# Second softmax: the division by the row sums moved from a scaling pass into the transposing products

**Trace summary.** One profiled execution on the slowest core, in us unless ns is written; L12 is line 12 of the kernel. 1 busy time (PEld: TensorE's weight loads), 2 busy tenths in 40 slices (PEclk: granted clock), 3 DMA queues, 4 the chain that ended last, 5 costly groups with the idle time before them and its releaser, 6 DMA issues.

```text
span 2361.0 us, 57031 instructions
## 1 busy us (share of the span) xinstructions
PE 1992.7 (84%) x15478; PEld 1435.8 (61%) x15478; DVE 1602.6 (68%) x5038; ACT 1497.1 (63%) x6061; POOL 1132.6 (48%) x1611
## 2 busy tenths in 40 slices
PE   2689999999999999999989999999999855887880
PEld 2456666666666666666666666666666535777770
DVE  1356787878888788787777788878888542444443
ACT  0577787777888788787877888878888311222220
POOL 2322445444454445444444445445444334777771
PEclk9789899999999999999999999999999756887775
DMA  7844444444455555544454444444411117544446
GB/s 99 97 69 69 72 73 73 73 73 72 73 79 81 78 81 79 80 73 72 80 92 74 73 73 73 73 72 78 67 33 34 61 20 110 131 129 123 126 109 163
DMA packets 240080, 192.32 MB, mean 81 GB/s; under 512 B 89151, under 2 KB 220368, under 8 KB 239840
## 3 DMA queue, kind: packets, MB, share of 16 engines
q1 hardware_dynamic: 180576, 149.24, 40.0%
q10 hardware_dynamic: 42624, 27.05, 4.6%
q0 software_dynamic: 16640, 13.13, 2.4%
HBM read 170.41 MB, written 21.08 MB: 81 GB/s over the span
## 4 chain that ended last, share of the span: by engine, by line
PE 56%; DVE 15%; DMA 12%; issue 6%; ACT 4%; ACTq 3%; SPq 3%; POOL 1%; DVEq 0%; POOLq 0%
PE ps_o L724 6%; DMA gate_scratch<-combT 5%; PE ps_t L710 4%; PE ps_b L767 4%; PE ps_s L700 4%; DMA gates_b<-gate_scratch 3%; PE ps_o L624 3%; PE ps_b L908 3%; ACTq L1108 2%; PE ps_s L701 2%; PE ps_b L771 2%; DVE hid L1293 2%; PE ps_c L639 2%; PE ps_o L726 2%; PE ps_b L639 2%
## 5 line engine op out<-in xcount | busy, mean ns | idle before, releaser
L496 POOL TENSOR_SCALAR_AFFINE_SELECT e<-e 98x196 f32<-98x196 f32 x512 | 200.9, 392 | 677.3 <-ACT e L985 673.9
L985 ACT ACTIVATE e<-ps_s,nmax 98x196 f32<-98x196 f32 x1024 | 433.3, 442 | 97.0 <-DVE nmax L1202 96.7
L995 ACT ACTIVATE p<-e,rins 98x98 f32<-98x98 f32 (+1 forms) x1024 | 433.3, 448 | 4.3 <-POOL e L496 4.2
L1202 DVE TENSOR_REDUCE nmax<-ps_s 98x2 f32<-98x392 f32 x512 | 272.2, 532 | 63.5 <-PE ps_s L701 62.4
L582 POOL DMA_INDIRECT y_scratch<-yo,dst x264 | 257.0, 973 | 102.2 <-issue 69.8
L504 POOL DMA_INDIRECT rows_scratch<-rows,posi x256 | 255.6, 998 | 95.6 <-issue 90.6
L724 PE MATMUL ps_o<-pt,vt 98*64 98x196 f32 x1024 | 288.7, 365 | 0.0
L1101 ACT ACTIVATE hT<-ps_b 128x128 f32<-128x128 f32 x264 | 73.3, 278 | 296.8 <-PE ps_b L908 210.6
L1293 DVE SCALAR_TENSOR_TENSOR hid<-ps_b,nb,gates_b 128x392 f32<-128x392 f32 x256 | 159.8, 624 | 148.1 <-PE ps_b L772 98.1
L1220 DVE TENSOR_TENSOR p<-p,rins 98x294 f32<-98x294 f32 x512 | 245.0, 478 | 4.3
L710 PE MATMUL ps_t<-ident,p 98*98 98x98 f32 x1536 | 226.1, 257 | 18.7 <-ACT pt L937 15.6
(11 more groups left out here) (254 smaller groups left out, 4939.2 us busy)
## 6 DMA issues: line engine op xcount, KB each, us to landing
gates_b<-gate_scratch SPq DMA_DIRECT2D x128, 392.0 KB, 5.8
xin<-in_x SPq DMA_DIRECT2D x192, 196.0 KB
xin<-in_x SPq DMA_DIRECT2D x192, 189.0 KB
wt<-in_E1W ACTq DMA_DIRECT2D x264, 96.0 KB
xr<-rows_scratch SPq DMA_DIRECT2D x264, 33.0 KB
raw<-y_scratch SPq DMA_DIRECT2D x32, 196.0 KB
y_scratch<-yo,dst POOLq DMA_INDIRECT x264
rows_scratch<-rows,posi POOLq DMA_INDIRECT x256
```

The costliest lines, as they stand in the source:

```text
L985: last = act.activation(e1[k % NA][:, b, :], ps_s[k % 2][0:LB, L * b:L * b + L], ACT.Exp, bias=nmax[k % NA][:, b:b + 1], accum_out=sums[k ...
L995: last = act.activation(p2[k % NA][:, LB * b:LB * b + LB * (b + 1)], e1[k % NA][:, b, 0:LB * (b + 1)], ACT.Exp, scale=rins[k % NA][:, 0, b ...
L1202: dve.tensor_reduce(nmax[k % NA][:], ps_s[k % 2][0:LB, 0:2 * L].rearrange("p (b m) -> p b m", b=2), AX, ALU.max, negate=True).then_inc(max ...
```

**Starting point.**

- time, median of 3 runs: 2361.23 us (2350.66 to 2363.01)
- profiled execution: its time, its span: 2363.01 us, 2361.0 us
- TensorE products busy: 1992.7 us, 84% of the span
- TensorE weight loads busy: 1435.8 us, 61%
- VectorE busy: 1602.6 us, 68%
- ScalarE busy: 1497.1 us, 63%
- GpSimd busy: 1132.6 us, 48%
- TensorE busy from 150 to 1750 us: nine tenths or more of nearly every slice

**Computes.**

```python
h = tok_embed(x)                                     # (64, 196, 64)
z = layernorm(h)
q, k, v = z @ Wq.T, z @ Wk.T, z @ Wv.T               # 8 heads of 64
scores = einsum('bhld,bhmd->bhlm', q, k) * 64 ** -0.5
attn = softmax(scores)                               # first
attn = where(causal, attn, -1e9)
attn = softmax(attn)                                 # second
h = h + einsum('bhlm,bhmd->bhld', attn, v) @ Wo.T
h = h + moe8(layernorm(h))                           # 8 experts, top 2
h = h + sigmoid_attention(layernorm(h))
h = h + moe64(layernorm(h))                          # 64 experts, top 2
```

**Change tried.**

`scale_step`, VectorE's multiplication of `p2` by the reciprocals, is gone. Instead GpSimd builds, for each step, two 98 x 98 diagonal matrices that hold the reciprocals of the two halves of the rows (`diag_step`), in one of two buffers `dg`, once the reciprocals are there and the transposes of two steps before have read that buffer. TensorE makes the three blocks as ordinary f32 products `p2_block.T @ diagonal` in place of transposes through the identity, and waits for the second exponential and the diagonal. So `p2` stays undivided.

```diff
 ORD_PE = "SVbUNCdTcPEBD"
 ORD_ACT = "etuxHbhNvcCdBD"
-ORD_DVE = "rNmubcCsdBD"
+ORD_DVE = "rNmubcCdBD"
...
+        dg = [sb(f"dg{i}", [LB, 2, LB]) for i in range(2)]
...
+            def diag_step(n, k):
+
+                pool.wait_ge(r_done, SUB * n + k + 3)
+                if not (isinstance(n, int) and n == 0 and k < 2):
+                    pool.wait_ge(t_mm, SUB * n + k - 1)
+                each = rins[(k + 2) % NA][:, 1, :, 0:1].to_broadcast([LB, 2, LB])
+                pool.affine_select(out=dg[k % 2][:], in_=each, compare_op=ALU.is_equal, fill=0.0, base=0,
+                                   pattern=[[0, 2], [-1, LB]], channel_multiplier=1).then_inc(dg_done, 1)
...
                     if x := due(r, parity, k, 0, SUB - 1):
                         pool_stage_a(x[0], x[1])
+                    if x := due(r, parity, k, 2, SUB + 1):
+                        diag_step(x[0], x[1] - 2)
...
             def t_step(n, k):
 
-                pe.wait_ge(p2_done, SUB * n + k + 1)
+                pe.wait_ge(e2_done, SUB * n + k + 1)
+                pe.wait_ge(dg_done, SUB * n + k + 1)
                 shared(v_evac, "v")
                 shared(t_evac, "t")
                 for c in range(3):
-                    end = pe.transpose(ps_t[0:LB, LB * c:LB * c + LB], p2[k % NA][:, LB * c:LB * c + LB], ident[0:LB, 0:LB])
+                    end = mm(ps_t[0:LB, LB * c:LB * c + LB], p2[k % NA][:, LB * c:LB * c + LB], dg[k % 2][:, (c + 1) // 2, :],
+                             start=True, stop=True)
                 end.then_inc(t_mm, 1)
...
-            def scale_step(n, k):
-                dve.wait_ge(r_done, SUB * n + k + 3)
-                part = p2[k % NA][:].rearrange("p (c m) -> p c m", m=LB)
-                each = rins[(k + 2) % NA][:, 1].rearrange("p b o -> p (b o)")[:, 1:4]
-                dve.tensor_tensor(part, part, each.unsqueeze(2).to_broadcast([LB, 3, LB]), ALU.mult).then_inc(p2_done, 1)
...
-                        elif op == "s":
-                            scale_step(n, at - 2)
```

More of the change, by code:

```diff
@@ L233, in vit_tower @@
         s_mm, max_done, e1_done, mask_done, r_done = sem("s_mm"), sem("max_done"), sem("e1_done"), sem("mask_done"), sem("r_done")
-        e2_done, p2_done, t_mm, t_evac, pv_mm = sem("e2_done"), sem("p2_done"), sem("t_mm"), sem("t_evac"), sem("pv_mm")
+        e2_done, dg_done, t_mm, t_evac, pv_mm = sem("e2_done"), sem("dg_done"), sem("t_mm"), sem("t_evac"), sem("pv_mm")
         c_cen, c_var, c_x, c_self, c_vs, c_rs, c_rb, c_cs = sem("c_cen"), sem("c_var"), sem("c_x"), sem("c_self"), sem("c_vs"), sem("c_rs"), sem("c_rb"), sem("c_cs")
@@ L1359, in round_ @@
                     for op in ORD_DVE:
-                        first, to = {"m": (-1, 14), "r": (0, 17), "s": (2, 17), "u": (-2, 12), "N": (LN_AT[2], LN_AT[2])}.get(
+                        first, to = {"m": (-1, 14), "r": (0, 17), "u": (-2, 12), "N": (LN_AT[2], LN_AT[2])}.get(
                             op, (B_FROM, B_FROM + len(PARTS_B) - 1) if op in "bcd" else (C_FROM, C_FROM + len(PARTS_C) - 1))
```

**Outcome.** The kernel now needs 2.9% more time.

The kernel after took 2425.56 us (median of 12 runs, 2413.44 to 2435.66) against 2357.85 us for the kernel before in the same comparison: a ratio of 1.0288, 95% interval 1.0258 to 1.0319, so it is about 68 us slower.

What follows compares the result with a forecast made beforehand. No single engine was taken to bound the long attention loop, TensorE being the main limit (56% of the chain, VectorE 15%). TensorE +90, GpSimd +10 and VectorE -50 gave about +50 us: 2408 us, range 2335 to 2465.

Steps and rivals of the forecast that it cites:

- The term for TensorE: Attention loop: three transposes a step become six product records, 0.25 us more a step, 128 us, about 90 us counting.
- The term for VectorE: Attention loop: removing 512 scalings, 245 us busy and mostly off the path, relieves the chain by 30 to 55 us.
- The term for GpSimd: Attention loop: 512 more selects, about 200 us; diagonals queued behind other work hold the transposes, perhaps 10 us in all.
- +90 +10 -50: Whole change: TensorE's records, late GpSimd diagonals and VectorE's relief sum to about +50 us; slower 0.7.
- The way to a faster kernel that the prediction named: Attention loop: extra records fit TensorE's gaps, VectorE's queue, 15% shorter, releases everything earlier; about 2305 us, faster 0.2.

**Why the prediction was right in sum, and where its terms were wrong.**

Forecast were 2408 us and a slowdown of 50 us; the kernel took 2425.56 us, 68 us more than before (ratio 1.0288, 1.0258 to 1.0319). The direction and the range held, but the terms of the sum did not all hold, and that it came out near is partly luck: by the medians the costs of TensorE and GpSimd were 32 us too large together, and the 50 us that VectorE was to give back did not come.

**Main cause.** A transpose of a 98 x 98 f32 block is one record on TensorE, and a plain f32 product of the same size is two. The kernel before with nothing changed but this, products with the identity in place of transposes, took 2434.88 us against 2367.18 us: 68 us, ratio 1.0310 (1.0242 to 1.0379), about as much as the whole change. Records went from 1536 to 3072, and a step's three blocks from 0.26 to 0.52 us on the chain. TensorE's granted clock in the loop was 0.97 before and after, so the 68 us are longer work and not a lower clock. The Trainium skill's page "FP8 and Floating Point Precision", section "TensorE Precision Notes", says that a true f32 product goes through the array in four passes. An estimate by that page: four passes of a block's 98 columns are 392 columns, and an f16 product that moves 392 columns took 0.17 us on the chain of the kernel after; a block took 0.52 / 3 = 0.17 us, which agrees.

The price in time depends on what else the kernel does, and the clock accounts for most of that. With the scaling taken out of both kernels, products cost 36 us (2433.39 against 2397.81 us). With the diagonals built and waited for as well, they cost nothing clear: the ratio was 1.0288 with products and 1.0264 (1.0186 to 1.0341) with transposes. But without the scaling, the kernels with transposes ran at a lower clock: 0.883 to 0.899 over the span, against 0.904 to 0.914 before and 0.906 to 0.930 with products. Span times clock, averaged over runs, is the time at full clock, waits included. With products and with transposes it was 2215 and 2154 us (scaling kept), 2219 and 2131 us (scaling out), 2226 and 2165 us (scaling out, diagonals in, measured in two comparisons): 61 to 88 us for the products in each pair.

**The term for TensorE: right mechanism, somewhat too large.** The prediction took two records for each product, 0.25 us more a step, and let 90 of 128 us reach the end by the transposes' share of the chain. With the scaling kept, the isolated price was 68 us by the medians, and 57 to 90 us by the interval of the ratio. Added were 512 x 0.26 = 133 us; TensorE's time without a record in the loop shrank by 47 us (130.5 to 83.3), so part of it went into gaps.

**The term for VectorE: wrong in size, and for the kernel before in sign.** The prediction scaled VectorE's share of the chain (15%, 354 us) by the 15% of its work that goes, which is 53 us, and took 30 to 55 us as gained. With the scaling taken out and transposes kept, the kernel took 2397.81 us, 31 us more than before (ratio 1.0146, 1.0081 to 1.0211). With products, taking it out changed nothing (2433.39 against 2434.88 us). That step failed because it treated the chain's share of an engine as time to be won. VectorE's share of the chain did fall, from 15% to 8% of the span, but the chain then ran through TensorE and the wait for the gates: TensorE came earlier to products that need the gates' trip through DRAM, waited 48.0 us for them instead of 31.5, and its granted clock in the loop was 0.94 instead of 0.97. Around one of these waits TensorE idled 3.17 us, and the next 12 us ran at clock 0.50. With values loaded ahead of time in place of the gates, the same removal won 21 us (2294.39 against 2315.64 us), so the wait for the gates is what turned the gain into a loss. The stretches at half clock that began at this wait went from 34 to 123 us when the scaling was taken out of the kernel before. The rest of the half-clock time began elsewhere, at a wait of about 0.6 us for the input of the first experts' gating and the narrow products behind it (58 us before, 88 us with the early load and the scaling); what brings the clock down there stays open.

**The term for GpSimd: nothing measurable.** The prediction gave 10 us for diagonals that come late. With products and neither diagonals nor scaling the ratio was 1.0311 (1.0246 to 1.0376), against 1.0288 (1.0258 to 1.0319) for the kernel after, whose blocks waited for a diagonal once, 2.9 us. With transposes the diagonals' price stays unclear: 1.0264 (1.0186 to 1.0341) with them and 1.0146 (1.0081 to 1.0211) without, though there too TensorE waited for one only once, 2.2 us.

**The sum.** +90 +10 -50 was forecast; measured, one after the other from the kernel before, were +68 for the products, about 0 for taking the scaling out and about 0 for the diagonals. Taken in another order the steps differ, as above. The way to a faster kernel that the prediction named, VectorE's queue releasing everything earlier, didn't come: with the scaling gone TensorE waited at a DMA round trip, and its further records fitted only in part into its gaps.

**What to carry to other kernels.**

Before a transpose is turned into a product that does more, count the records of each: in f32 a product had two where the transpose had one, and on an engine with 130 us of gaps in 1758 us about half of the added 133 us was paid in time. An engine's share of the chain is not what its relief is worth: look for the wait that the released engine meets next, here a DMA round trip that comes once per pair. When a change takes work away and the kernel slows, compare length times granted clock of the stage: it tells less work from a lower clock. And measure a part of a change in more than one kernel: the products cost 68 us beside the scaling and 36 us without it.

**What the runs showed of the hardware that was not expected.**

Less work on VectorE lowered TensorE's clock, from 0.97 to 0.94 over the loop, with TensorE's own records unchanged (13160 and 13162). With the wait for the gates gone and the scaling kept, the clock still fell to half in 18 places from 200 us on, each time within 3 us of a wait of 0.6 to 0.8 us and the 8-column products that follow it. The weight load of a 98 x 98 f32 block took 167 to 170 ns for each record of a product, and 132 ns on average for a transpose. GpSimd's mask took 392 ns with VectorE's scaling and 369 ns without it, transposes and all else alike.
